# Tiles ahead of a recurrence: one fp32 exponential for the weights, value splits and row differences on GpSimd, and redrawn orders

**Profile.** The page is one execution under the profiler, slowest core; times in us unless marked ns, Lnnn a source line. Parts: engine busy times, 40 slices in busy tenths (PEclk is TensorE's granted clock), DMA queues, the critical chain, the costliest instruction groups (busy, mean ns, idle before and its releaser), DMA issues.

```text
span 606.7 us, 28900 instructions
## 1 busy us (share of the span) xinstructions
PE 565.8 (93%) x11372; PEld 465.7 (77%) x11372; DVE 518.9 (86%) x2287; ACT 432.4 (71%) x2266; POOL 202.3 (33%) x430
## 2 busy tenths in 40 slices
PE   6888788899999999999999999999999999999973
PEld 2555455788888888889888888888888888998862
DVE  6789987799988889888999999999778888889975
ACT  4687685577777777777777777777758677777764
POOL 2546355011100001110111111011100689898886
PEclk8999999999999999999999999999999999999997
DMA  6000000000000000000000000000000300000001
GB/s 221 2 2 1 2 1 2 3 4 4 4 3 4 3 4 3 3 4 4 4 4 4 4 4 4 4 3 4 2 4 2 73 19 18 19 21 16 20 15 31
DMA packets 8631, 8.33 MB, mean 14 GB/s; under 512 B 944, under 2 KB 7088, under 8 KB 8496
## 3 DMA queue, kind: packets, MB, share of 16 engines
q1 hardware_dynamic: 8208, 5.51, 3.3%
q10 hardware_dynamic: 288, 0.99, 0.5%
HBM read 3.35 MB, written 2.10 MB: 9 GB/s over the span
## 4 chain that ended last, share of the span: by engine, by line
PE 62%; POOL 24%; issue 9%; ACT 2%; DVE 1%; DMA 1%; POOLq 0%; SPq 0%; ACTq 0%
PE PS L1533 21%; PE PS L1583 14%; POOL prob_lo L498 4%; POOL r_dev L566 4%; PE PS L1554 4%; PE PS L1544 3%; POOL ln_small L576 3%; PE PS L1485 2%; PE PS L1492 2%; PE PS L1486 2%; PE PS L1548 2%; PE PS L1540 2%; POOL k L589 2%; PE PS L1460 2%; POOL k L552 2%
## 5 line engine op out<-in xcount | busy, mean ns | idle before, releaser
L687 ACT ACTIVATE y<-PS 128x16 f16<-128x16 f32 x512 | 93.7, 183 | 123.4 <-PE PS L1548 112.4
L1096 DVE TENSOR_TENSOR y_lo<-ys,y 128x16 f16<-128x16 f32 x512 | 97.2, 190 | 47.5 <-ACT ys L688 38.1
L1583 PE MATMUL PS<-ballast,ident 128*128 128x440 f16 (+7 forms) x614 | 135.8, 295 | 0.0
L1533 PE MATMUL PS<-y_lo,res_hi 128*128 128x8 f16 x2048 | 129.0, 169 | 3.5 <-DVE y_lo L1096 1.8
L1533 PE MATMUL PS<-y,res_hi 128*128 128x8 f16 x2048 | 127.4, 168 | 0.8 <-ACT y L687 0.7
L1533 PEld LDWEIGHTS PS<-y,res_hi 128*128 128x128 f16 x2048 | 96.4, 96 | 39.2 <-ACT y L687 19.2
L1533 PE MATMUL PS<-y,res_lo 128*128 128x8 f16 x2048 | 123.5, 166 | 0.0
L503 POOL TENSOR_TENSOR small<-small,minus_half 128x2 f32<-128x2 f32 x32 | 25.0, 782 | 291.5 <-DVE y_lo L1096 255.5
L688 ACT ACTIVATE ys<-PS 128x16 f32<-128x16 f32 x512 | 98.8, 193 | 0.0
L690 ACT ACTIVATE kp<-PS 128x16 f32<-128x16 f32 x512 | 98.4, 192 | 0.0
L1533 PEld LDWEIGHTS PS<-y_lo,res_hi 128*128 128x128 f16 x2048 | 85.8, 96 | 6.8 <-DVE y_lo L1096 5.4
(11 more groups left out here) (239 smaller groups left out, 1468.0 us busy)
## 6 DMA issues: line engine op xcount, KB each, us to landing
ys<-in_x SPq DMA_DIRECT2D x8, 256.0 KB, 8.4
out<-gate_all SPq DMA_DIRECT2D x24, 64.0 KB, 1.5
mats<-in_mats ACTq DMA_DIRECT2D x1, 709.0 KB, 5.1
last<-h_all SPq DMA_DIRECT2D x4, 128.0 KB, 2.7
last<-gate_all SPq DMA_DIRECT2D x4, 128.0 KB, 2.5
out<-last SPq DMA_DIRECT2D x16, 32.0 KB, 1.9
rows<-in_rows ACTq DMA_DIRECT2D x1, 257.5 KB, 7.7
wall<-in_wall SPq DMA_DIRECT2D x1, 256.0 KB, 4.9
```

The lines of the kernel that those rows point to most:

```text
L687: a_.activation(y16[:, :].rearrange("p (m b) -> p m b", m=NH), pre, ACT.Tanh, scale=back).then_inc(y16_ready, 1)
L1096: v.tensor_tensor(y_lo[:, :], state(i * STEPS + t), y16[:, :], ALU.subtract).then_inc(lo_ready, 1)
L1533: t_.matmul(dst[:, m, :], wts[:, k, m * P:m * P + P], st[:, k * B:k * B + B], start=False, stop=False, skip_group_check=True)
L1583: t_.matmul(at[:, 0:size], ident16[:, :], ballast[:, 0:size], start=False, stop=True, skip_group_check=True)
```

**Timings so far.**

- median of 3 runs (lowest to highest): 608.33 us (607.89 to 609.17)
- span of the profiled execution: 606.7 us
- busy over the span: PE, PEld, DVE, ACT, POOL: 93%, 77%, 86%, 71%, 33%
- 20 to 40 us, busy us of 20: PE, DVE, ACT, POOL: 17.66, 16.08, 14.92, 12.20
- 40 to 60 us: 17.10, 18.34, 15.14, 10.42
- 60 to 80 us: 16.38, 18.43, 14.37, 9.49
- 80 to 100 us: 17.25, 16.80, 13.45, 10.41
- granted TensorE clock, 20 to 120 us: 1.00 in each 20 us

**Task.**

```python
def _attn(q, k, v, scale):                      # D = 8, four heads: two intra, two inter
    scores = jnp.einsum('bld,bmd->blm', q, k) / scale
    w = jax.nn.softmax(scores, axis=-1)
    return jnp.einsum('blm,bmd->bld', w, v)
...
ecg_out = qkv_ecg_inter + alpha * qkv_ecg_intra
pcg_out = qkv_pcg_inter + gamma * qkv_pcg_intra
h = jnp.concatenate([ecg_out, pcg_out], axis=-1)
...
x_norm = _ln(x, norm_g, norm_b)                 # x = _layernorm(h)
xin = jnp.einsum('bsd,hd->sbh', x_norm, W_in)
def res_step(prev, xt):                         # 512 steps, one after the other
    new = jnp.tanh(xt + prev @ W_res.T)
    new = LEAK * new + (1.0 - LEAK) * prev
    return (new, new)
...
gate = jax.nn.sigmoid(x @ W_gate.T + b_gate)
```

**Patch.** For the tiles 0 to 7 there is one exponential for each head, in fp32 (`prob`), and a head is weighed by four fp32 products (`weigh_whole`) with fp32 values (`v32`, two batches deep) in place of twelve fp16 ones. ScalarE writes the projected values to `v32`; GpSimd splits them into the fp16 pair that tiles 8 to 31 read (`split_values`), where ScalarE and VectorE made that pair before. GpSimd also forms the row differences of tiles 0 to 6, in two operations where VectorE took one, and no longer forms `prob_lo`. The matmuls on constant data (`keep_clock`) inside the loop are taken out, and the orders of TensorE, ScalarE, VectorE and GpSimd in the loop are redrawn. TensorE now turns the shift of tile `j+1` ahead of the last weighing of tile `j`, with a projection and `gate(j-1)` behind that weighing; VectorE forms the queries of tile `j+1` ahead of the sums of tile `j`.

```diff
@@ -115,6 +115,8 @@
         q_stack = keep[:, B * NQ * NA * VW // 2:B * NQ * NA * VW // 2 + B * L // 2].bitcast(F16).rearrange("p (b l) -> p b l", b=B)
         k32 = sb("k32", [P, B * L // 2])
         k_stack = k32[:, :].bitcast(F16).rearrange("p (b l) -> p b l", b=B)
+
+        v32 = sb("v32", [P, 2, NQ, NA, PV])
 
         picks = sb("picks", [P, 3, NA, D])
         picked = sb("picked", [P, 4, NA])
...
@@ -491,11 +498,22 @@
                 g.tensor_tensor(s_two[:, first:last], s_col[:, first:last], minus_half[:, :].to_broadcast([P, last - first]), ALU.pow
                                 ).then_inc(sc_root, 1)
 
-            def low_part(j, a):
-                pool.wait_ge(prob_ready, j * NA + a + 1)
-                if j > 0:
-                    pool.wait_ge(pv_done, (j - 1) * NA + a + 1)
-                g.tensor_tensor(prob_lo[:, a, :], prob[:, a, :], prob_hi[:, a, :], ALU.subtract).then_inc(prob_lo_ready, 1)
+            def split_values(b, k):
+                pool.wait_ge(values_taken, 2 * b + k + 1)
+                whole = v32[:, b % 2, 2 * k:2 * k + 2, :, 0:C].rearrange("p n a c -> p (n a) c")
+                vals = values[:, b * NQ + 2 * k:b * NQ + 2 * k + 2, :, :].rearrange("p n a w -> p (n a) w")
+                g.tensor_copy(vals[:, :, 0:C], whole).then_inc(values_high, 1)
+                pool.wait_ge(values_high, 2 * b + k + 1)
+                g.tensor_tensor(vals[:, :, PV:VW], whole, vals[:, :, 0:C], ALU.subtract).then_inc(values_split, 1)
+
+            def difference(j):
+                b, q = j % B, j // B
+                now, before = (xn[:, b, 1 + q * P - back:1 + q * P - back + P] for back in range(2))
+                dst = xd[:, :].rearrange("p (q t b) -> p q t b", q=2, b=B)[:, q % 2, :, b]
+                pool.wait_ge(xn_ready, j + 1)
+                g.tensor_scalar(dst, before, -KEEP, None, ALU.mult).then_inc(xd_kept, 1)
+                pool.wait_ge(xd_kept, j + 1)
+                g.tensor_tensor(dst, dst, now, ALU.add).then_inc(xd_ready, 1)
 
             def norm_root(j):
                 pool.wait_ge(stat_ready, j + 1)
...
@@ -534,9 +552,15 @@
             g.tensor_copy(mix[:, 2:3], gamma_col).then_inc(mix_made, 1)
             root(1, B, 2)
             mixes()
+            split_values(0, 0)
+            split_values(0, 1)
             for j in range(AHEAD - 1):
-                for a in range(NA):
-                    low_part(j, a)
+                if j + 1 < B:
+                    split_values(j + 1, 0)
+                if j > 0:
+                    difference(j - 1)
+                if j + 1 < B:
+                    split_values(j + 1, 1)
                 norm_root(j)
                 gate_scale(j)
             for i in range(FIRST_DECAY):
...
@@ -616,15 +640,18 @@
                 act.wait_ge(scaled, 1 if b < 1 else 2)
                 if k < 2:
                     if b > 0:
-                        act.wait_ge(stacked, n - 3)
+                        act.wait_ge(stacked, 2 * (b - 1) + k + 1)
                     a_.activation(rounded[:, k, :], PS[:, n % 2, :], ACT.Identity, scale=sign_s[:, k, b:b + 1],
                                   bias=k_bias[:, b:b + 1] if k else 0.0).then_inc(rounded_ready, 1)
                 else:
                     if n == 2:
                         act.wait_ge(const_ready, 3)
-                    v1 = values[:, b * NQ + 2 * (k - 2):b * NQ + 2 * (k - 2) + 2, :, 0:C].rearrange("p n a c -> p (n a) c")
+                    if b > 1:
+                        act.wait_ge(pv_done, (b - 2) * NA + NA)
+                        act.wait_ge(values_split, 2 * (b - 2) + k - 2 + 1)
+                    v1 = v32[:, b % 2, 2 * (k - 2):2 * (k - 2) + 2, :, 0:C].rearrange("p n a c -> p (n a) c")
                     a_.activation(v1, PS[:, n % 2, :].rearrange("p (a c) -> p a c", c=C), ACT.Identity, scale=s_col[:, b:b + 1]
-                                  ).then_inc(rounded_ready, 1)
+                                  ).then_inc(values_taken, 1)
 
             e_of = [act.alloc_register(f"e_of_{b}") for b in range(B)]
 
...
@@ -635,12 +662,16 @@
             def weights_of(j, a):
                 if a == 0:
                     act.wait_ge(turned_ready, j + 1)
-                if j > 0:
-                    act.wait_ge(prob_lo_ready, (j - 1) * NA + a + 1)
-                a_.activation(prob[:, a, :], X[a], ACT.Exp, scale=e_of[j % B])
+                if j > B:
+                    act.wait_ge(prob_lo_ready, (j - 1 - B) * NA + a + 1)
+                elif j > 0:
+                    act.wait_ge(pv_done, (j - 1) * NA + a + 1)
+                one = a_.activation(prob[:, a, :], X[a], ACT.Exp, scale=e_of[j % B])
+                if j < B:
+                    one.then_inc(prob_ready, 1)
 
             def high_part(j, a):
-                if j > 0:
+                if j > B:
                     act.wait_ge(pv_done, (j - 1) * NA + a + 1)
                 a_.activation(prob_hi[:, a, :], X[a], ACT.Exp, scale=e_of[j % B]).then_inc(prob_ready, 1)
 
...
@@ -701,31 +732,27 @@
             evacuate(0, 3)
             for j in range(AHEAD - 1):
                 weights_of(j, 0)
+                if j > 1:
+                    gate_tanh(j - 2)
                 weights_of(j, 1)
-                high_part(j, 0)
                 if j == 0:
                     evacuate(1, 0)
-                high_part(j, 1)
-                if j == 0:
                     evacuate(1, 1)
-                weights_of(j, 2)
                 if j + 1 < B:
                     evacuate(j + 1, 2)
-                high_part(j, 2)
+                weights_of(j, 2)
                 weights_of(j, 3)
+                if j + 1 < B:
+                    evacuate(j + 1, 3)
+                    take_scale(j + 1)
                 if j > 0:
                     hat_taken(j - 1)
-                if j + 1 < B:
-                    evacuate(j + 1, 3)
-                high_part(j, 3)
-                if j + 1 < B:
-                    take_scale(j + 1)
-                if j > 0:
-                    gate_tanh(j - 1)
                 if j + 2 < B:
                     evacuate(j + 2, 0)
+                heads(j)
+                if j + 2 < B:
                     evacuate(j + 2, 1)
-                heads(j)
+            gate_tanh(AHEAD - 3)
             for p in range(8, STEPS):
                 work(p, AHEAD - 1)
                 if p == 13:
...
@@ -867,15 +894,9 @@
                                        ).then_inc(scaled, 1)
 
             def stack(b, k):
-                n_ = b * 4 + k
-                dve.wait_ge(rounded_ready, n_ + 1)
-                if k < 2:
-                    out_, exact = (q_stack, k_stack)[k][:, b, :], pick_s[:, k, b:b + 1]
-                    v.scalar_tensor_tensor(out_, PS[:, n_ % 2, :], exact, rounded[:, k, :], ALU.mult, ALU.subtract).then_inc(stacked, 1)
-                else:
-                    vals = values[:, b * NQ + 2 * (k - 2):b * NQ + 2 * (k - 2) + 2, :, :].rearrange("p n a w -> p (n a) w")
-                    v.scalar_tensor_tensor(vals[:, :, PV:VW], PS[:, n_ % 2, :].rearrange("p (a c) -> p a c", c=C), s_col[:, b:b + 1],
-                                           vals[:, :, 0:C], ALU.mult, ALU.subtract).then_inc(stacked, 1)
+                dve.wait_ge(rounded_ready, 2 * b + k + 1)
+                out_, exact = (q_stack, k_stack)[k][:, b, :], pick_s[:, k, b:b + 1]
+                v.scalar_tensor_tensor(out_, PS[:, k, :], exact, rounded[:, k, :], ALU.mult, ALU.subtract).then_inc(stacked, 1)
 
             def in_magnitudes():
                 seq(v.tensor_scalar(ro_tmp[:, :], in_raw, -1.0, None, ALU.mult))
...
@@ -1228,15 +1249,11 @@
             shift_rest(0)
             take_bounds()
             queries(0)
-            stack(0, 2)
             scales(1, B, 1)
-            stack(0, 3)
             stack(1, 0)
+            stack(1, 1)
             for j in range(AHEAD - 1):
-                if j + 1 < B:
-                    stack(j + 1, 1)
-                if j > 0:
-                    hat(j - 1)
+                top_of(j + 1, 0)
                 if j == 2:
                     reach_of_sum()
                 if j == 3:
...
@@ -1245,14 +1262,14 @@
                     readout_gains()
                 if j == 5:
                     first_states()
-                top_of(j + 1, 0)
                 top_of(j + 1, 1)
-                if j + 1 < B:
-                    stack(j + 1, 2)
                 top_of(j + 1, 2)
                 if j > 0:
-                    difference(j - 1)
-                    gate_in(j - 1)
+                    hat(j - 1)
+                top_of(j + 1, 3)
+                shift(j + 1)
+                shift_rest(j + 1)
+                queries(j + 1)
                 if j == 2:
                     powers_of_two()
                 if j == 3:
...
@@ -1263,16 +1280,14 @@
                     weights_low()
                 if j == 6:
                     weights_in()
-                if j + 1 < B:
-                    stack(j + 1, 3)
```

(94 more changed lines are left out.)

**Predicted.** TensorE was to become the loop's next limit: 72.5 us against about 85, a gain of 12 us, less 1 us for waits and longer GpSimd setup, nothing changed behind the loop; 597 us, range 591 to 604.

**Outcome.** Run time went up by 1.3%.

| | before | after |
|---|---|---|
| median (lowest to highest) | 608.75 us (607.89 to 611.18) | 619.04 us (613.79 to 632.58) |
| ratio after to before, 95% interval | | 1.0134 (1.0086 to 1.0182) |
| span of the profiled execution | 606.7 us | 618.1 us |
| mean granted TensorE clock over it | 0.989 | 0.964 |

The kernel became slower by about 1.3%, where 12 us less had been forecast. The changed kernel also scatters: its executions of 613.79, 618.21 and 619.87 us had mean granted clocks of 0.977, 0.966 and 0.964. One more, of 632.58 us at 0.913, is left out of the ratio as disturbed, though it too is longer at a lower clock.

A forecast was written before the change was run, and what follows sets the result against it.

The forecast's parts named there:

- a slower kernel 8 in 100: Loop without constant matmuls: clock falls to half, a tile costs about 12 us, kernel ends near 620 us; chance 0.08.
- its sum: Loop over the tiles ahead: 11 us first tile, 9.0 tiles 1 to 6, 7.5 last; 72.5 us against about 85.
- The relief of ScalarE and VectorE: Per loop tile: four exponentials (2.5 us) off ScalarE; two value splits and one difference (2.3 us) off VectorE.
- The term of TensorE's work: Per loop tile: sixteen fp32 matmuls take 1.8 to 3.2 us; with projections, scores, turns and gate, 7.8 us of work.
- the 1.2 us allowed for waits: Per tile, tiles 1 to 6: 9.0 us estimated where TensorE work is 7.8 us, as waits are not all hidden.
- GpSimd's new work: In the loop: GpSimd gets other work of about the old size, with slack until the next tile's norm.

**Why the prediction was wrong.**

**The main cause of the slower time is TensorE's clock.** The change took out the matmuls on constant data that had kept TensorE busy in its waits in the loop, and TensorE fell from 2.4 to 1.2 GHz three times there, behind single waits of 2.6, 1.6 and 0.9 us. With the waits filled with such matmuls and all else of the change kept, the kernel took 608.63 us against 607.98 before it (ratio 1.0019, 0.9994 to 1.0044), where the change itself took 619.04 us. The filled kernel's profiled execution is 12.7 us shorter, and its tiles 0, 5, 6 and 7 are 12.1 us shorter together: their mean granted clocks were 0.61, 0.76, 0.69 and 0.84 in the changed kernel and 1.00 in the filled one. Tiles 1 to 4, at full clock in both, took the same time to 0.1 us. The kernel before with only its constant matmuls taken out also lost the clock, and took 612.74 us. The Trainium skill, page "TensorE: Matmul & The Clock Gate", section "What's actually happening", puts it so: "the default state is throttled, and activity releases the throttle"; the trace agrees in direction, as the loop with its waits filled stood at 1.00 and the one without fell to 0.50.

**The prediction named this and gave a slower kernel 8 in 100.** It wrote that the clock could fall to half in the loop and the kernel end near 620 us. Yet its sum priced every tile at a clock of 1.00 and put the cost of a fall at nothing, without a reason. That is the step that failed: the term measured 10.4 us, the difference of 619.04 and 608.63 us. The row of the old profile with a clock of 1.00 in every 20 us of the loop had the constant matmuls in it, and is no evidence for a kernel without them. Even with them the loop before had up to 2.5 us of wait in a tile, 1.3 us at a time, and the change put its waits elsewhere without removing them.

**The relief of ScalarE and VectorE came about as forecast; what it is worth in time is shown only in part.** The prediction took 2.5 us a tile from ScalarE and 2.3 us from VectorE. With the waits filled, ScalarE's busy time from 40 to 60 us, two tiles, fell from 15.14 to 11.61 us and VectorE's from 18.34 to 14.38 us. With the weighing in sixteen fp16 products besides, which leaves out the low parts, the loop took 73.7 us against 85.0 before, and the kernel 598.69 us, near the 597 us forecast. But that kernel has a third of the fp16 products of the one before, so its gain is in part TensorE's, and how much of it is the relief of the other two was not measured.

**The term of TensorE's work was mis-sized, and it took most of that gain.** The forecast was 1.8 to 3.2 us a tile for sixteen fp32 products of 66 columns, from two products of 128 columns that start every 0.44 us. Its lower end read that spacing as streaming, which would shrink with the columns. It measured 3.85 us, 0.23 to 0.24 us a product, as much as one of 128 columns; with 33 columns in three quarters of the products, a weighing of two heads still took 1.80 us against 1.83. Forty-eight fp16 products had taken about 1.7 us by the starts of a tile's rows before, where the prediction had 1.5. TensorE's work in a tile was summed to 7.8 us and measured 9.71 us; as all but the weighing measured about 5.9 us, the sum had left some 1.9 us for it, the lower end of its own range. So at full clock a tile took 10.05 us and not 9.0, though the single wait in it was 0.25 us, less than the 1.2 us allowed for waits, and the loop with its waits filled took 82.2 us, not 72.5. With fp16 products in place of the fp32 ones it was 8.5 us shorter.

The group rows from 20 us to the end of the loop show the difference in the weight loads, the fp32 ones after and the fp16 ones before (busy us, mean ns, idle before):

```profile
L1511 PEld LDWEIGHTS PS<-v,prob 128*128 128x128 f32 x256 | 38.9, 233 | 4.6 <-issue 3.8 <-ACT prob L669 0.3
```

```profile
L1485 PEld LDWEIGHTS PS<-keep,prob_hi 128*128 128x128 f16 x128 | 9.3, 101 | 5.7 <-issue 5.7
```

The 233 ns are a mean over both clocks; with the clock held it is 191 ns. The Trainium skill, page "TensorE: Matmul & The Clock Gate", section "Weight-path perf modes — Fast Weight Load (FWL) and DoubleRow", says that the fast weight load is on for 128 weights of a type other than FP32, and that fp32 has no win from it. By that rule the trace agrees in direction: an fp32 load is about twice as long, and a product has two. The Trainium skill, the same page, section "LDWEIGHTS (loading the stationary operand)", puts the nanoseconds of a load at its columns over 1.2, which gives estimates of 107 ns for 128 and 53 ns for 64. The first is near the measured 114 ns from record to record; the second isn't, as with 64 weight columns it was still 97 ns.

**GpSimd's new work was taken as free, and it was not quite.** Its busy time in the loop stayed near the old one, as forecast. But the subtraction that splits values reads two operands from SBUF for 1.17 us, and the VectorE operation that scales the four heads' coefficients (`coef`), also with two SBUF operands, is held until it ends where the two meet. In the changed kernel, GpSimd, VectorE, ScalarE and TensorE from 79 to 83 us:

```profile
79.40 1.17 POOL L507 TENSOR_TENSOR keep<-v,keep 128x512 f16<-128x512 f32 x1
```

```profile
79.64 0.95 DVE L1021 TENSOR_TENSOR coef<-coef,mix_s 128x4 f32<-128x4 f32 x1
```

```profile
80.62 0.52 ACT L681 ACTIVATE o_mul<-PS,coef 128x64 f32<-128x64 f32 x2 [2.48 <-DVE coef L1021]
```

```profile
82.65 0.84 PE L1477 MATMUL PS<-k,keep 32*128 32x512 f16 x2 [1.62 <-DVE k L899]
```

`coef` is 128x4 and takes 0.16 us alone; here it ends at 80.59 with GpSimd's 80.57. ScalarE's scaling of the heads (`o_mul`), its read of the key projection, VectorE's second read of it (`k`) and the first score all stand behind it, so this hold is part of the 1.62 us wait ahead of the second fall of the clock. It costs a tile about 1 us. VectorE's `coef` ahead of tile 4, with all waits filled and with only the first wait filled:

```profile
61.49 1.18 DVE L1021 TENSOR_TENSOR coef<-coef,mix_s 128x4 f32<-128x4 f32 x1
```

```profile
61.61 0.16 DVE L1021 TENSOR_TENSOR coef<-coef,mix_s 128x4 f32<-128x4 f32 x1
```

Behind the first, tile 4 took 11.23 us; behind the second, in the same place of the same order, it took 10.21 us. Two more kernels of that order, which leave out a part of the weighing, agree: 11.19 us with a `coef` of 1.18 us, and 9.99 us with one of 0.16 us. The Trainium skill, page "SBUF — State Buffer", section "SBUF: two separate sides", calls the pair of ports that the two engines share an "exclusive lock" held for the whole instruction, and lists VectorE operations with two SBUF inputs, against a GpSimd operation that reads SBUF, among those that want it; the trace agrees, as the two end within 0.02 us of each other. Its share of the clock's falls is not shown: no run took the subtraction away, and with only the first wait filled tile 5 had the same hold of 0.95 us and the same wait, 1.63 us, and no fall behind it.

**What to carry to other kernels.**

Before matmuls on constant data are taken out, treat the clock row of the old profile as valid only with them; look at every wait that TensorE has in the new order, and price the stage at half clock beside the sum. When fp16 pairs are traded for one fp32 product, count weight loads too, not streamed columns alone: here twelve fp16 products of a head took about 0.4 us and four fp32 ones 0.9. Relief of two engines is worth only what the third one leaves: sum the third at measured rates of the same operand type, and scale a rate with the streamed columns only where a row shows that it does.

**What the runs showed of the hardware.**

- One program does not always get one clock. The changed kernel's executions took 613.79 to 619.87 us at mean clocks of 0.977 to 0.964 with the same program, and filling all waits still left a scatter of 606.47 to 613.28 us.
- TensorE fell to half clock behind a wait of 1.62 us in one execution and stayed at full clock behind one of 1.63 us, in the same place of the same order, in another; that one fell 16 us later behind single waits of 0.46 and 0.77 us.
- An fp32 product appears as two records, 0.114 us from start to start with 128 weight columns, whether 66 or 33 columns stream, and still 0.097 us with 64 weight columns.
- A VectorE operation of 0.16 us with two SBUF operands took up to 1.18 us while GpSimd subtracted two SBUF operands.
